# Batch 1's feed-forward input products as seven block products in place of eight

**Profile.** How to read it: one execution, slowest core, us unless ns; L and a number is a source line. 1 busy time by engine, 2 the same in 40 slices (tenths; PEclk the granted TensorE clock), 3 DMA queues, 4 the chain that set the end, 5 groups by cost and what they waited for, 6 DMA issues and landing times.

```text
span 537.4 us, 10421 instructions
## 1 busy us (share of the span) xinstructions
PE 525.8 (98%) x4176; PEld 294.3 (55%) x4176; DVE 386.3 (72%) x430; ACT 367.8 (68%) x698; POOL 158.1 (29%) x163
## 2 busy tenths in 40 slices
PE   8899999999999999999999999999999999999997
PEld 7685653333333333344343333332268988888887
DVE  5737899999999999997979999995525431121212
ACT  3557458998998998987979988999964432232222
POOL 5128522122032220033310010102745742223322
PEclk9999999999999999999999999999999999999999
DMA  5478995012623513302400700000000010010101
GB/s 213 164 227 298 242 291 171 13 56 74 117 59 87 111 51 76 70 23 59 84 14 15 140 13 22 17 14 23 22 14 9 1 40 1 2 40 0 41 0 40
DMA packets 23446, 39.67 MB, mean 74 GB/s; under 512 B 7437, under 2 KB 10125, under 8 KB 23397
## 3 DMA queue, kind: packets, MB, share of 16 engines
q1 hardware_dynamic: 21140, 32.18, 21.9%
q10 hardware_dynamic: 2256, 6.82, 4.7%
HBM read 21.58 MB, written 15.07 MB: 68 GB/s over the span
## 4 chain that ended last, share of the span: by engine, by line
PE 89%; DVE 5%; ACT 3%; DMA 1%; issue 1%; ACTq 0%; POOL 0%; DVEq 0%
PE psum L1222 31%; PE psum L1240 29%; PE psum L1343 25%; DVE nmax L1056 2%; PE psum L1370 1%; ACT prob L918 1%; PE psum L1199 1%; DVE xs L1048 1%; PE psum L1323 1%; DMA scr_qk<-qk_parts 1%; DMA qc<-in_coef 1%; PE psum L1307 1%; PE psum L1279 1%; ACT qk_parts L835 0%; ACTq L529 0%
## 5 line engine op out<-in xcount | busy, mean ns | idle before, releaser
L1056 DVE TENSOR_REDUCE nmax<-psum 128x1 f32<-128x1024 f32 x256 | 309.2, 1221 | 21.7 <-PE psum L1240 21.7
L925 ACT ACTIVATE prob<-psum 128x512 f32<-128x512 f32 x456 | 246.2, 597 | 29.7 <-PE psum L1307 7.4
L1240 PE MATMUL psum<-k_st,q_st 48*128 48x512 f32 x512 | 176.9, 445 | 1.1 <-DVE nmax L1056 0.8
L1307 PE MATMUL psum<-q_st,k_st 50*128 50x512 f32 x456 | 166.5, 445 | 0.4 <-DMA q_st<-scr_max 0.4
L1343 PE MATMUL psum<-prob,v_sb 128*17 128x256 f32 (+1 forms) x1928 | 157.3, 398 | 1.2 <-ACT prob L918 0.4
L1240 PEld LDWEIGHTS psum<-k_st,q_st 48*128 48x128 f32 x512 | 73.3, 184 | 101.6 <-DVE nmax L1056 83.9
L1183 DVE TENSOR_TENSOR h_f<-psum,silu_g 128x512 f32<-128x512 f32 x32 | 22.1, 690 | 84.1 <-PE psum L1222 75.6
L1343 PEld LDWEIGHTS psum<-prob,v_sb 128*17 128x17 f32 x1928 | 32.0, 95 | 82.1 <-ACT prob L925 67.9
L973 ACT ACTIVATE silu_g<-psum 128x512 f32<-128x512 f32 x32 | 19.1, 596 | 75.0 <-PE psum L1222 75.0
L1307 PEld LDWEIGHTS psum<-q_st,k_st 50*128 50x128 f32 x456 | 69.1, 184 | 2.2 <-issue 0.8
L791 POOL TENSOR_TENSOR h_lo<-h_f,h_hi 128x512 fp32r<-128x512 f32 x32 | 41.3, 1292 | 76.4 <-ACT h_hi L948 76.4
(11 more groups left out here) (112 smaller groups left out, 559.8 us busy)
## 6 DMA issues: line engine op xcount, KB each, us to landing
scr_qk<-qk_parts SPq DMA_DIRECT2D x16, 512.0 KB, 3.9
k_st<-scr_qk SPq DMA_DIRECT2D x12, 384.0 KB, 6.4
q_st<-scr_qk SPq DMA_DIRECT2D x12, 384.0 KB, 8.9
scr_qk<-qk_parts SPq DMA_DIRECT2D x16, 256.0 KB, 5.1
f_raw<-in_ft ACTq DMA_DIRECT2D x6, 512.0 KB, 3.8
attn<-ot SPq DMA_DIRECT2D x64, 32.0 KB, 2.0
x_t<-in_xt SPq DMA_DIRECT2D x3, 512.0 KB, 3.2
out_x<-attn SPq DMA_DIRECT2D x3, 512.0 KB, 2.9
```

The costliest lines, as they stand in the source:

```text
L925: nc.scalar.activation(prob_of(s, *HEAD_ORDER[h]), e_bank("S", s, h), ACT.Exp).then_inc(e_used, 1)
L1056: nc.vector.tensor_reduce(out=nmax[:, b, e, pair, t:t + 1], in_=max_slot(item), axis=AX.XY, op=ALU.max, negate=True).then_inc(max_used, 1)
L1240: return nc.tensor.matmul(max_slot(item)[:, half, :], q_st[g % SLOTS][rows, pair, lt * P:(lt + 1) * P], k_st[g % SLOTS][rows, pair, half * ...
L1307: nc.tensor.matmul(e_bank("S", s, i), k_st[g % SLOTS][rows, pair, kt * P:(kt + 1) * P], q_st[g % SLOTS][rows, pair, half * HALF:(half + 1) ...
```

**Timings so far.**

| | before |
|---|---|
| median of 3 runs | 542.25 us (540.5 to 547.49) |
| the profiled execution's own time | 539.16 us |
| its span | 537.4 us |
| TensorE (PE) busy | 525.8 us, 98% |
| VectorE (DVE) busy | 386.3 us, 72% |
| ScalarE (ACT) busy | 367.8 us, 68% |
| GpSimd (POOL) busy | 158.1 us, 29% |
| chain that ended last | PE 89%; the feed-forward line L1222 31% |

**Computes.**

```python
def _swiglu(x, gate_w, hid_w, out_w):
    return jax.nn.silu(x @ gate_w.T) * (x @ hid_w.T) @ out_w.T

x = x + _attention(_tc_rmsnorm(x, t, g1w, g1b, b1w, b1b), Wq, Wk, Wv, Wo)
return x + _swiglu(_tc_rmsnorm(x, t, g2w, g2b, b2w, b2b), gate_w, hid_w, out_w)
```

**Change tried.** Batch 1's 16 units become four groups of two blocks of hidden units (`i`) by two token chunks (`j`). The two feature blocks (`kt`) are the inner index. Each of gate (`G`) and hidden (`H`) is made for a group by seven block products in place of eight, from four sums of weight blocks and four of token blocks, split into high and low. The sums are made during units 8 to 15. The seven products use the four ring banks; ScalarE copies the first product out, VectorE adds the others to it.

```diff
-        ffn_units = [(c, ht) for c in range(NCH) for ht in range(HT)]
+        ffn_units = [(c, ht) for c in range(BCH) for ht in range(HT)]
...
-               + [("F", n) for n in range(8, len(ffn_units) + OUT_LAG)])
+               + [step for i in range(2 * SUMS)
+                  for step in [("sum", i // SUMS, i % SUMS)] + ([("turn", i - 2)] if 2 <= i < 6 else []) + [("F", 8 + i)]]
+               + [("F", 16), ("G", 0), ("F", 17), ("H", 0), ("G", 1), ("O", 0, 0, 4), ("H", 1), ("G", 2), ("O", 1, 0, 4),
+                  ("H", 2), ("G", 3), ("O", 2, 0, 2), ("H", 3), ("O", 2, 2, 4), ("O", 3, 0, 4)])
...
+        BLOCKS = ((1, 1), (0, 0), (1, 0), (0, 1))
...
+            def copy_first(g, w):                                    # ScalarE
+                i = 2 * g + w
+                act.wait_ge(product_filled, PRODUCTS * i + 1)
...
+                    act.wait_ge(added, ADDS * (i - 1))
+                nc.scalar.activation(partial[w][:, :], psum[:, A_BANK, :], ACT.Copy).then_inc(first_copied, 1)
...
+                elif what == "H":
+                    g = rest[0]
+                    copy_first(g, 1)
+                    for k in range(len(BLOCKS)):
+                        if k == len(BLOCKS) - 1 and g + 1 < GROUPS:
+                            copy_first(g + 1, 0)
+                        high_block(g, k)
...
+            def second(i):                                           # VectorE
+                dve.wait_ge(first_copied, i + 1)
+                dve.wait_ge(product_filled, PRODUCTS * i + 2)
+                nc.vector.tensor_tensor(partial[i % 2][:, :], psum[:, B_BANK, :], partial[i % 2][:, :], ALU.add
+                                        ).then_inc(added, 1)
+                dve.wait_ge(product_filled, PRODUCTS * i + 3)
+                dve.wait_ge(added, ADDS * i + 1)
+                nc.vector.tensor_tensor(third[:, :], psum[:, C_BANK, :], partial[i % 2][:, :], ALU.add).then_inc(added, 1)
...
+            def hidden(g, k, src):
+                n = h_no(g, k)
+                dve.wait_ge(silu_done, len(BLOCKS) * g + k + 1)
+                dve.wait_ge(h_lo_ready, n - 1)
+                nc.vector.tensor_tensor(h_f[n % 2][:, :], src, silu_g[k][:, :], ALU.mult).then_inc(h_made, 1)
...
+            def gate_blocks(g):
+                i = 2 * g
+                second(i)
+                if g:
+                    last_hidden(g - 1)
+                add_22(i, silu_g[0][:, :])
+                add_21(i, silu_g[2][:, :])
+                add_12(i, silu_g[3][:, :])
+            def hidden_blocks(g):
+                i = 2 * g + 1
+                second(i)
+                dve.wait_ge(h_lo_ready, h_no(g, 0) - 1)
+                add_22(i, h_f[0][:, :])
+                dve.wait_ge(added, ADDS * i + 3)
+                hidden(g, 0, h_f[0][:, :])
+                dve.wait_ge(product_filled, PRODUCTS * i + 5)
+                hidden(g, 1, psum[:, A_BANK, :])
+                add_21(i, third[:, :])
+                add_12(i, partial[1][:, :])
+                dve.wait_ge(added, ADDS * i + 4)
+                hidden(g, 2, third[:, :])
+                if g == GROUPS - 1:
+                    last_hidden(g)
...
+            def seven_products(g, w):                                # TensorE
+                i = 2 * g + w
...
+                elif w:
+                    pe.wait_ge(silu_done, len(BLOCKS) * g + 2)
+                else:
+                    pe.wait_ge(h_made, len(BLOCKS) * (g - 1) + 2)
+                product(A_BANK, weight(w, g, 0, 0), b11, True)
...
+                    pe.wait_ge(added, ADDS * (i - 1) + 1)
+                product(B_BANK, weight_sum(w, g, 1), token_sum(1), True)
...
+                    pe.wait_ge(added, ADDS * (i - 1) + 4)
+                product(C_BANK, weight_sum(w, g, 2), token_sum(2), True)
...
+                    pe.wait_ge(added, ADDS * (i - 1) + 5)
+                product(D_BANK, weight_sum(w, g, 0), token_sum(0), True)
+                pe.wait_ge(first_copied, i + 1)
+                product(A_BANK, weight(w, g, 0, 1), b21, False)
+                pe.wait_ge(added, ADDS * i + 2)
+                product(C_BANK, weight(w, g, 1, 1), token_sum(3), False)
+                pe.wait_ge(added, ADDS * i + 3)
+                product(D_BANK, weight_sum(w, g, 3), b22, False)
```

More of the change, by code:

```diff
@@ L55 @@
 HT = HIDDEN // P
+GROUPS = HT // 2
+SUMS = 4
+PRODUCTS = 7
+ADDS = 5
 DVE_CHUNKS = 3
@@ L137, in build @@
         scope_b.close()
-        yn_hi += [sb(f"yn_hi{i}", [P, KT, CW], f32r) for i in range(BCH, NCH)]
-        yn_lo += [sb(f"yn_lo{i}", [P, KT, CW], f32r) for i in range(BCH, NCH)]
-        silu_g = [sb(f"silu_g{i}", [P, CW], f32) for i in range(2)]
+        silu_g = [sb(f"silu_g{i}", [P, CW], f32) for i in range(4)]
         h_f = [sb(f"h_f{i}", [P, CW], f32) for i in range(2)]
-        h_hi = [sb(f"h_hi{i}", [P, CW], f32r) for i in range(3)]
-        h_lo = [sb(f"h_lo{i}", [P, CW], f32r) for i in range(3)]
+        partial = [sb(f"partial{i}", [P, CW], f32) for i in range(2)]
+        third = sb("third", [P, CW], f32)
+        h_hi = [sb(f"h_hi{i}", [P, CW], f32r) for i in range(4)]
+        h_lo = [sb(f"h_lo{i}", [P, CW], f32r) for i in range(4)]
+        sw_hi, sw_lo = (sb(f"sw_{part}", [P, 2, SUMS, GROUPS, P], f32r) for part in ("hi", "lo"))
+        yn_hi += [sb("yn_hi2", [P, KT, CW], f32r), sb("yn_hi3", [P, 1, CW], f32r)]
+        yn_lo += [sb("yn_lo2", [P, KT, CW], f32r), sb("yn_lo3", [P, 1, CW], f32r)]
+        turn_3 = sb("turn_3", [P, 2, CW], f32r)
+        y_first = sb("y_first", [P, KT, CW], f32)
         psum = ctx.enter_context(nc.psum_tensor("psum", [P, 8, 512], f32))
@@ L318, in build @@
                 ring[0] += 1
+            elif step == ("O", GROUPS - 1, 0, 4):
+                for c in range(BCH, NCH):
+                    for tt in range(CT):
+                        plan_tile(("out", c, tt), 2 * (c - BCH) + tt // 2)
+        ring_total = list(bank_total)
         coef_loaded = sem("coef_loaded")
@@ L383, in build @@
         h_used = sem("h_used")
+        sum_made = sem("sum_made")
+        sum_hi_ready = sem("sum_hi_ready")
+        sum_lo_ready = sem("sum_lo_ready")
+        turn_made = sem("turn_made")
+        turn_hi_ready = sem("turn_hi_ready")
+        turn_lo_ready = sem("turn_lo_ready")
+        product_filled = sem("product_filled")
+        first_copied = sem("first_copied")
+        added = sem("added")
+        silu_done = sem("silu_done")
+        h_made = sem("h_made")
+        block_used = sem("block_used")
         stored = sem("stored")
@@ L447, in wait_h_used, with h_no, block_dst, weight @@
                 eng.wait_ge(h_used, c * (HT - 1) + ht + 1)
+        A_BANK, B_BANK, C_BANK, D_BANK = ring_banks
+        BLOCKS = ((1, 1), (0, 0), (1, 0), (0, 1))
+        def h_no(g, k):
+            return len(ffn_units) + len(BLOCKS) * g + k
+        def block_dst(c, tt):
+            return bank_of("out", c, tt)[:, tt % 2 * D:(tt % 2 + 1) * D]
+        def weight(w, g, i, kt):
+            ht = 2 * g + i
+            return [part[:, w, kt, ht * P:(ht + 1) * P] for part in (fw_hi, fw_lo)]
+        def weight_sum(w, g, k):
+            return sw_hi[:, w, k, g, :], sw_lo[:, w, k, g, :]
+        def token_sum(k):
+            out_w = [w[:, :, :].rearrange("p k d -> p (k d)") for w in (wo_hi, wo_lo)]
+            hi, lo = ((at_hi[:, 0, :], at_hi[:, 1, :]), (at_lo[:, 0, :], at_lo[:, 1, :]),
+                      (turn_3[:, 0, :], turn_3[:, 1, :]), out_w)[k]
+            return hi, lo
+        def normed(c, kt):
+            return (yn_f if c == NCH - 1 else y_first)[:, kt, :]
+        def norm_part(part, c, kt):
+            return part[c][:, 0 if c == NCH - 1 else kt, :]
+        spaces = (partial[0], partial[1], third, silu_g[3])
+        def space(i):
+            return spaces[i][:, :].rearrange("p (g c) -> p g c", g=GROUPS)
+        def sum_space(k):
+            return space((1, 3, 0, 2)[k])
+        def turn_space(k):
+            return (y_first[:, 0, :], yn_f[:, 1, :], yn_f[:, 0, :], y_first[:, 1, :])[k]
+        norm_no = {(BCH, 0): 0, (BCH, 1): 1, (NCH - 1, 1): 2}
         def wait_item(eng, *item):
@@ L785, in _ @@
                     add_residuals(c)
-                elif step[0] == "y_T":
+                elif step[0] == "y_T" and step[1:] in norm_no:
                     low_part2(step[1], step[2])
+                elif step[0] == "sum":
+                    _, w, k = step
+                    pool.wait_ge(sum_hi_ready, SUMS * w + k + 1)
+                    nc.gpsimd.tensor_tensor(sw_lo[:, w, k, :, :], sum_space(k), sw_hi[:, w, k, :, :].bitcast(f32),
+                                            ALU.subtract).then_inc(sum_lo_ready, 1)
+                elif step[0] == "turn":
+                    hi, lo = token_sum(step[1])
+                    pool.wait_ge(turn_hi_ready, step[1] + 1)
+                    nc.gpsimd.tensor_tensor(lo, turn_space(step[1]), hi.bitcast(f32), ALU.subtract
```

(183 more changed lines are left out.)

29 lines of the change are left out of this document (26 added, 3 removed).

**After the run.** The edit cost 3.2% of the run time.

The changed kernel takes 559.95 us (median of 6 runs, 556.27 to 568.64) against 542.39 us before, measured beside it: the ratio is 1.0324, 95% interval 1.0278 to 1.0369. It is slower by 3.2%. Two of the six runs lie 2% above the fastest, at a lower granted clock, and the ratio leaves such runs of either kernel out. The profiled execution took 557.28 us, with a span of 555.5 us.

A forecast was written before the change was run, and what follows sets the result against it. The prediction took TensorE to bound the stage in which the change acts and summed 542.25 - 5.5 (matmuls saved) + 6.8 (waits) + 1.0 (end) = 544.5 us, expecting 539.5 to 549 us in 8 cases of 10.

The forecast's parts named there:

- Saving, 24 matmuls of 0.229 us, 5.5 us: Stage of the groups: seven products of three passes replace eight, eight times over, taking 5.5 us off TensorE's path.
- Preparation beside units 8 to 15, priced at nothing: Units 8 to 15: weight and token sums, some twenty VectorE operations near 0.69 us plus splits, fit beside the units, costing nothing.
- Waits between hidden and gate products, 6.8 us: Three places where a gate group directly follows a hidden group: TensorE idles 2.2 to 2.3 us each, 6.8 us in all.
- The chain: Hidden to gate group: twelve VectorE operations, two ScalarE operations and the last product make 11.8 us; TensorE needs 9.6 us.
- The end, 1 us: End of the kernel: eight output adds of 0.42 us crowd where there were four, 1 us more.
- The strongest case for a slower kernel: Units 8 to 15: GpSimd falls behind, holding each output product by 1.5 us; about 557 us; slower by over 2%: 0.06.

**Why the prediction was wrong.**

The forecast was 544.5 us, within 2% of the kernel before; measured were 559.95 against 542.39 us.

The main cause of the loss is that the preparation of Strassen's sums was not free. It holds TensorE up by 9.7 us during the last eight feed-forward units of batch 0 (units 8 to 15). With the sums left out this stretch takes 35.00 us in place of 44.66, as before the change. The other large part are waits of TensorE between hidden and gate products, 10.9 us. Together these outweigh the 5.5 us saved.

- **Saving, 24 matmuls of 0.229 us, 5.5 us.** Right: a group's seven products take 4.81 us where nothing waits, 0.229 us for each of 21 matmuls.
- **Preparation beside units 8 to 15, priced at nothing.** Wrong, and this is the step that failed. The prediction gave VectorE some twenty operations of 0.69 us and let them fall into its idle time; the trace has 24, four of them casts. Two things were missed. First, the order of the queues: in ScalarE's queue a sum's high part, which waits for VectorE, stands ahead of the unit's silu and of the high part of h, and in GpSimd's a sum's low part stands ahead of the low part of h, for which TensorE waits. Second, VectorE and GpSimd hold each other up. A VectorE operation with two inputs in SBUF takes 0.69 us alone and 1.64 to 1.78 us beside a GpSimd operation, which itself goes from 1.29 to about 1.73 us. With the sums' high and low parts moved behind the unit's own work in ScalarE's and GpSimd's queues, the 44.66 us of this stretch became 40.87; with GpSimd's low parts of the sums left out, 38.99; with both edits, 35.00, so nothing was left of the 9.7 us. With the order mended but GpSimd's low parts kept, VectorE was busy for 37.03 of 40.87 us; without the low parts the same 37 instructions took 25.00 us. The low parts also lengthen GpSimd's own queue, and that share was not separated. The Trainium skill, "SBUF — State Buffer", section "Who interferes with whom", says that a VectorE instruction with two SBUF inputs contends with a GpSimd instruction that reads SBUF, and one with at most one SBUF input (outside the two-port modes, in which VectorE holds the ports that it shares with GpSimd) does not. The trace agrees for the multiply that takes one input from PSUM: it kept 0.68 to 0.69 us. A cast of one SBUF tile did not keep its time: it took 0.43 us alone and 1.40 us beside a GpSimd operation.
- **Waits between hidden and gate products, 6.8 us.** Right in mechanism, too small: each of the three stretches of 42 matmuls, a hidden group and the next gate group, loses 3.6 us or more (13.26 in place of 9.6 us), 10.9 us in all without what a lower clock adds. The chain was counted at 11.8 us (its terms add up to 11.7). It missed that the third multiply waits 0.38 us for GpSimd and then takes 1.67 us beside GpSimd's next low part, and the latencies from engine to engine. With output products moved into two of the three places 5.7 us came back, VectorE's work unchanged.
- **The end, 1 us.** It is 1.5 us.
- **TensorE's clock.** The sum has no term for it. A lower clock cost 1.2 us in the third of these stretches and the output product behind it (13.90 in place of 13.26 us, 3.42 in place of 2.87).

Against the trace before, the forecast was 15.8 us short: 9.7 for the preparation, 4.1 for the three waits, 1.2 for the clock, 0.5 at the end, 0.3 ahead of unit 8. The strongest case for a slower kernel that the prediction named, 557 us because GpSimd falls behind during units 8 to 15, was close in time and place (the five waits there all end with GpSimd's low part), but got a chance of 0.06, and its number was in part luck: it gave 12 us to these units and 6.8 us to the waits in the groups, which took 9.7 and 10.9. GpSimd's 22 operations at 1.29 us would fill only 28.4 of 35 us; it fell behind because what feeds it came late and because each engine slowed the other.

An estimate from these stretches: with units 8 to 15 at 35.00 us and the groups at 69.60 us the kernel would stand 0.9 us above the kernel before there, and 1.5 us more at the end. No such kernel was run, and 35.00 us was reached only with work left out. Even so the scheme would gain nothing.

**What to carry to other kernels.**

Work put "beside" a busy engine came free here only where it stood behind, not ahead of, the critical work in each in-order queue that it passes through, and where its operations kept their price beside their neighbours. Price a VectorE operation with two SBUF inputs at its time beside GpSimd, not alone. Where a scheme saves a few matmuls but makes each result depend on a row of adds, put other matmuls between dependent groups, and count whether the chain fits under them: here 5.5 us of saved matmuls met 10.9 us of exposed chain.

**What the runs showed of the hardware.**

VectorE and GpSimd in the profile of the changed kernel around 450 us. VectorE, one after the other, all inputs in SBUF up to the cast, then the multiply from PSUM:

```profile
448.50 1.75 DVE L1330 TENSOR_TENSOR yn_f<-yn_f 128x512 f32<-128x512 f32 x1
450.18 1.78 DVE L1331 TENSOR_TENSOR yn_f<-yn_f,y_first 128x512 f32<-128x512 f32 x1
451.99 0.43 DVE L1340 CAST at_lo<-yn_f 128x512 fp32r<-128x512 f32 x1
452.33 0.68 DVE L1459 TENSOR_TENSOR h_f<-psum,silu_g 128x512 f32<-128x512 f32 x1
```

GpSimd:

```profile
447.99 1.71 POOL L778 TENSOR_TENSOR h_lo<-h_f,h_hi 128x512 fp32r<-128x512 f32 x1
449.67 1.73 POOL L875 TENSOR_TENSOR sw_lo<-third,sw_hi 128x512 fp32r<-128x512 f32 x1
452.49 1.29 POOL L880 TENSOR_TENSOR at_lo<-yn_f,at_lo 128x512 fp32r<-128x512 f32 x1 [1.09 <-DVE at_lo L1340]
```

Two operations of 0.69 and 1.29 us that run side by side, in a row of such operations on both engines, take 1.75 and 1.73 us: more than the longer alone, a little less than the 1.98 us of one after the other. The last GpSimd operation, which starts beside the multiply from PSUM, takes 1.29 us again.

Where GpSimd has only the low part of h, the order is plain. The first two lines are from the kernel without GpSimd's low parts of the sums, a sum on VectorE and the GpSimd operation beside it. The last is a sum in the same kernel with the order of the queues mended too, where GpSimd's operation ran from 457.42 to 458.72 us.

```profile
449.65 1.79 DVE L1283 TENSOR_TENSOR third<-fw_hi,fw_lo 128x512 f32<-128x512 f32 x1
449.61 1.29 POOL L778 TENSOR_TENSOR h_lo<-h_f,h_hi 128x512 fp32r<-128x512 f32 x1 [2.50 <-ACT h_hi L1030]
...
458.25 1.01 DVE L1306 TENSOR_TENSOR partial<-third,partial 128x512 f32<-128x512 f32 x1
```

GpSimd, which started first, kept its time, and VectorE's operation ended 0.54 us after GpSimd's in both cases, whether it had started 0.04 or 0.83 us behind it. The time for which it was held stands inside its own duration, and no wait is shown for it.

A wait costs TensorE more than its row says:

```profile
486.65 0.39 PE L1498 MATMUL psum<-yn_hi,sw_hi 128*128 128x512 f32 x1
487.41 0.50 PE L1498 MATMUL psum<-yn_hi,fw_lo 128*128 128x512 f32 x1 [0.37 <-DVE h_f L1370]
487.75 0.39 PE L1498 MATMUL psum<-yn_lo,fw_hi 128*128 128x512 f32 x1
```

The starts lie 0.76 and 0.34 us apart in place of 0.23 each: 0.64 us lost around 0.37 us of idle time. The four waits of the first stretch of 42 matmuls, 2.51 us of idle time, cost 3.6 us at full clock.

TensorE's granted clock fell to half for a few microseconds in places behind such waits. The stretches around the wait of 2.23 us in units 8 to 15: the wait, then two in which TensorE is busy throughout, then full clock; the last line is 2 us from within the third.

```profile
457.04:462.18 5.14, 2.91 (x15) 2.08 (x13) 4.26 (x5) 2.50 (x6) 4.71 (x4) 1.00 0.00 0
462.18:463.83 1.65, 1.65 (x13) 1.65 (x14) 1.62 (x2) 0.49 (x1) 1.65 (x1) 0.91 0.00 0
463.83:468.03 4.20, 4.20 (x13) 3.33 (x13) 2.19 (x3) 1.70 (x3) 3.84 (x3) 0.63 0.00 0
468.03:469.46 1.43, 1.43 (x13) 1.42 (x12) 1.17 (x2) 0.00 (x0) 1.43 (x2) 1.00 0.05 11
...
464.00:466.00 2.00, 2.00 (x7) 1.52 (x6) 2.00 (x3) 0.00 (x0) 1.81 (x2) 0.50 0.00 0
```

The twelve 512-column matmuls of that unit took 4.20 us in place of 2.75, part of the time at 1.2 GHz (granted clock 0.50) in place of 2.4 GHz. The kernel before had a clock of 1.00 through the same work. In the groups the third stretch of 42 matmuls took 13.90 us in place of 13.26, and the half output product behind it 3.42 us in place of 2.87, 1.2 us together.

That the waits alone bring the clock down is not shown. With ScalarE's copy of a gate group's first product moved one place ahead, which changes nothing in units 8 to 15, TensorE had the same waits there (1.45, 1.36, 1.30 and 2.23 us) and a clock of 1.00 throughout; it then waited another 0.59 us, and the stretch took 44.37 in place of 44.66 us. So in these units the clock did not decide. And four of the eight profiles have a clock of 0.90 to 0.93 between 50 and 100 us, in work that is the same in all.
